# Attention in split float32: the moves of the probabilities issued by ScalarE instead of SyncE

**Profile.** One profiled execution on the slowest core, in us unless ns is written; L12 is line 12 of the kernel. 1 busy time (PEld: TensorE's weight loads), 2 busy tenths in 40 slices (PEclk: granted clock), 3 DMA queues, 4 the chain that ended last, 5 costly groups with the idle time before them and its releaser, 6 DMA issues.

```text
span 712.9 us, 11763 instructions
## 1 busy us (share of the span) xinstructions
PE 705.1 (99%) x3085; PEld 581.0 (81%) x3085; DVE 525.4 (74%) x905; ACT 367.6 (52%) x771; POOL 336.3 (47%) x261
## 2 busy tenths in 40 slices
PE   9899999999999999999999999999999999999998
PEld 6688888888888888888888888888888888888886
DVE  5888677767777777777777677777777776768775
ACT  5466455545544554555455455545544554556441
POOL 4475544454444355444444544554444445355520
PEclk9999999999999999999999999999999999999999
DMA  7999999999999999999999999999999999999934
GB/s 259 307 354 359 311 286 300 309 298 284 311 303 306 306 312 312 286 310 293 292 313 295 292 297 297 326 306 286 303 303 315 286 298 283 276 310 315 299 99 169
DMA packets 115959, 209.69 MB, mean 294 GB/s; under 512 B 12898, under 2 KB 78434, under 8 KB 99816
## 3 DMA queue, kind: packets, MB, share of 16 engines
q1 hardware_dynamic: 115944, 209.52, 95.9%
HBM read 142.36 MB, written 33.55 MB: 247 GB/s over the span
## 4 chain that ended last, share of the span: by engine, by line
PE 95%; DVE 0%; issue 0%; DVEq 0%
PE ps_o L572 48%; PE ps_s L572 47%; DVE k_lo L436 0%; DVE o_sb L486 0%; DVE q_lo L436 0%; DVEq L135 0%
## 5 line engine op out<-in xcount | busy, mean ns | idle before, releaser
L297 POOL TENSOR_TENSOR v_lo<-v_sb,v_hi 128x512 fp32r<-128x512 f32 x128 | 170.1, 1330 | 236.3 <-ACT v_hi L353 236.2
L368 ACT ACTIVATE p_sb<-ps_s,negmax 128x512 f32<-128x512 f32 x128 | 88.0, 688 | 311.3 <-DVE negmax L458 311.3
L290 POOL TENSOR_TENSOR q_sb<-q_sb,bias 128x512 f32<-128x512 f32 x126 | 169.4, 1346 | 111.9 <-DMA q_sb<-in_x_t 108.5
L458 DVE TENSOR_REDUCE negmax<-ps_s 128x1 f32<-128x512 f32 x128 | 88.4, 691 | 141.9 <-PE ps_s L572 141.9
L572 PE MATMUL ps_o<-v_hi,pT_hi 128*128 128x512 f32 x512 | 137.1, 389 | 2.6 <-ACT pT_hi L361 2.6
L572 PE MATMUL ps_s<-k_hi,q_lo 128*128 128x512 f32 x512 | 138.0, 391 | 0.7 <-DVE q_lo L436 0.7
L572 PE MATMUL ps_s<-k_hi,q_hi 128*128 128x512 f32 x512 | 138.0, 391 | 0.0
L572 PE MATMUL ps_s<-k_lo,q_hi 128*128 128x512 f32 x512 | 136.9, 389 | 0.0
L572 PE MATMUL ps_o<-v_lo,pT_hi 128*128 128x512 f32 x512 | 136.9, 389 | 0.0
L572 PE MATMUL ps_o<-v_hi,pT_lo 128*128 128x512 f32 x512 | 136.8, 389 | 0.0
L572 PEld LDWEIGHTS ps_o<-v_hi,pT_hi 128*128 128x128 f32 x512 | 95.9, 188 | 23.2 <-ACT pT_hi L361 3.0
(11 more groups left out here) (31 smaller groups left out, 301.2 us busy)
## 6 DMA issues: line engine op xcount, KB each, us to landing
v_sb<-in_fside SPq DMA_DIRECT2D x32, 1024.0 KB, 8.9
pb_sb<-p_sb SPq DMA_DIRECT2D x512, 64.0 KB, 5.3
x_sb<-in_x SPq DMA_DIRECT2D x32, 1024.0 KB, 8.3
out<-o_sb SPq DMA_DIRECT2D x128, 256.0 KB, 8.6
k_sb<-in_fside_t SPq DMA_DIRECT2D x31, 1024.0 KB, 9.0
q_sb<-in_x_t SPq DMA_DIRECT2D x31, 1024.0 KB, 9.1
bias<-in_embed_rows SPq DMA_DIRECT2D x31, 256.0 KB, 7.5
q_sb<-in_x_first SPq DMA_DIRECT2D x4, 256.0 KB, 4.6
```

The costliest lines, as they stand in the source:

```text
L290: pool.tensor_tensor(tile, tile, rows, ALU.add).then_inc(q_ready, 1)
L297: pool.tensor_tensor(v_lo[:, half, n, :], v_sb[:, half, n, :], v_hi[:, half, n, :].bitcast(F32), ALU.subtract).then_inc(vlo_done, 1)
L368: act.activation(p_sb[:, c % 4, :], ps_s[c % 4][:, :], ACT.Exp, bias=negmax[:, c % 4:c % 4 + 1], accum_out=rowsum[:, c % 4:c % 4 + 1]).the ...
L458: dve.reduce_max(negmax[:, c % 4:c % 4 + 1], ps_s[c % 4][:, :], axis=AX.X, negate=True).then_inc(max_done, 1)
```

**Starting point.**

- median of 3 runs: 715.87 us
- the profiled execution: 714.77 us, span 712.9 us, granted clock 1.000
- TensorE matmul: busy 705.1 us (99%)
- VectorE: busy 525.4 us (74%)
- ScalarE: busy 367.6 us (52%)
- GpSimd: busy 336.3 us (47%)
- DMA, queue q1: 95.9% of the time of 16 engines
- chain that ended last: TensorE 95%
- moves: 512 issues, 64 KB each, median 5.3 us from issue to landing

**Computes.**

```python
# x, f: (32, 512, 512) float32; stages: (32,) integers from 0 to 5; embed: (6, 512)
bias = embed[stages][..., None]
q = x + bias
attn = einsum('bsd,btd->bst', q, f)
attn = softmax(attn, axis=-1)
out = x + einsum('bst,btd->bsd', attn, f)
```

**Modification.** ScalarE issues the four moves of a step, behind its copy of the high part of the transposed probabilities of two steps before and ahead of its copies for keys, queries and values. It waits, as SyncE did, for the transposition that frees the buffer and for the exponential. SyncE keeps loads and stores, in the same order, and loses the waits for the exponential and for the transposition, so its loads in the opening follow each other without waiting for exponentials. The two kinds of DMA are now issued on two engines.

```diff
--- before.py
+++ after.py
@@ -175,12 +175,6 @@
                 if not isinstance(total, int) or total > 0:
                     sp.wait_ge(s, total)
 
-            def move_probabilities(m, c):
-                if exists(m, c):
-                    for a in QUADRANTS:
-                        sp.dma_start(pb_sb[Q * a:Q * a + Q, c % 4, :, :], p_sb[:, c % 4, P * a:P * a + P]
-                                     ).then_inc(moved[c % 4], 16)
-
             def store(m, c):
                 if exists(m, c):
                     sp.dma_start(out[2 * m + c // C, P * (c % C):P * (c % C) + P, :], o_sb[:, c % 4, :]
@@ -209,7 +203,7 @@
             def step(m, c):
 
                 phase = c % C
-                pT_before, exp_now, out_now = count(m, c - 3), count(m, c + 1), count(m, c - LAG_STORE + 1)
+                out_now = count(m, c - LAG_STORE + 1)
                 k_lo_before, q_before = count(m, c + C - 1), count(m, c - 1 + C - FIRST_Q)
                 q_lo_before, v_lo_before = count(m, c + 2), count(m, c + 1)
 
@@ -224,11 +218,6 @@
                     reach(vlo_done, v_lo_before)
                 if exists(m, c - LAG_STORE):
                     reach(out_done, out_now)
-
-                if exists(m, c):
-                    reach(pT_done, pT_before)
-                    reach(exp_done, exp_now)
-                move_probabilities(m, c)
                 load_batch(m, c)
                 store(m, c - LAG_STORE)
 
@@ -242,19 +231,11 @@
                 sp.dma_start(q_sb[:, 0, j, :, :], x_first[j, :, :, :]).then_inc(first_q_loaded[j], 16)
             load(sp, v_sb[:, 0, :, :], f_p, 0, 0, v_loaded[0])
             load(sp, k_sb[:, 1, :, :], f_t, 1, 0, k_loaded[1])
-            sp.wait_ge(exp_done, 1)
-            move_probabilities(0, 0)
             load(sp, q_sb[:, 1, :, :, :].rearrange("p j n s -> p j (n s)"), x_t_rows, 1, 0, q_loaded[1])
             sp.wait_ge(stage_ready, 1)
             load_bias(0, 1)
-            sp.wait_ge(exp_done, 2)
-            move_probabilities(0, 1)
             load(sp, x_sb[:, 0, :, :], x_p, 0, 0, x_loaded[0])
-            sp.wait_ge(exp_done, 3)
-            move_probabilities(0, 2)
             load(sp, v_sb[:, 1, :, :], f_p, 1, 0, v_loaded[1])
-            sp.wait_ge(exp_done, 4)
-            move_probabilities(0, 3)
 
             sp.wait_ge(qlo_done, C)
             load(sp, q_sb[:, 0, :, :, :].rearrange("p j n s -> p j (n s)"), x_t_rows, 2, 0, q_loaded[0])
@@ -368,9 +349,20 @@
                 act.activation(p_sb[:, c % 4, :], ps_s[c % 4][:, :], ACT.Exp, bias=negmax[:, c % 4:c % 4 + 1],
                                accum_out=rowsum[:, c % 4:c % 4 + 1]).then_inc(exp_done, 1)
 
+            def move_probabilities(m, c):
+
+                if not exists(m, c):
+                    return
+                wait(act, pT_done, m, 8, c - 3)
+                wait(act, exp_done, m, 8, c + 1)
+                for a in QUADRANTS:
+                    act.dma_start(pb_sb[Q * a:Q * a + Q, c % 4, :, :], p_sb[:, c % 4, P * a:P * a + P]
+                                  ).then_inc(moved[c % 4], 16)
+
             def step(m, c):
                 exponentials(m, c)
                 high_probabilities(m, c - LAG_PT)
+                move_probabilities(m, c)
                 high_keys(m, c + LEAD_K_HI)
                 high_queries(m, c + LEAD_Q_HI)
                 high_values(m, c + LEAD_V_HI)
@@ -389,30 +381,36 @@
             act.activation(bias[:, 0, 2:, :], ps_bias[:, 2:, :], ACT.Copy).then_inc(bias_loaded[0], 16)
             exponentials(0, 0)
             high_queries(0, 2)
+            move_probabilities(0, 0)
             high_values(0, 0)
             high_values(0, 1)
             high_queries(0, 3)
             exponentials(0, 1)
+            move_probabilities(0, 1)
             high_values(0, 2)
             high_values(0, 3)
             high_keys(0, 4)
             exponentials(0, 2)
             high_probabilities(0, 0)
+            move_probabilities(0, 2)
             high_keys(0, 5)
             high_keys(0, 6)
             exponentials(0, 3)
             high_probabilities(0, 1)
+            move_probabilities(0, 3)
             high_keys(0, 7)
             high_queries(0, 4)
             high_queries(0, 5)
             high_queries(0, 6)
             high_probabilities(0, 2)
             exponentials(0, 4)
+            move_probabilities(0, 4)
             high_queries(0, 7)
             high_values(0, 4)
             high_values(0, 5)
             exponentials(0, 5)
             high_probabilities(0, 3)
+            move_probabilities(0, 5)
             high_values(0, 6)
             high_keys(0, 8)
             high_keys(0, 9)
```

**Effect.** The kernel after takes 787.58 us (median of 4 runs, 774.73 to 791.81), the kernel before 716.10 us (median of 4, 714.42 to 716.68).

A forecast was written before the change was run, and what follows sets the result against it. The prediction took TensorE to bound the kernel before and ScalarE after the change; 715.9 us plus 6 for the loop's steps and 4 for the opening gave 726 us, range 715.5 to 750.

The forecast's parts named there:

- The bound and its change: Between 300 and 600 us: TensorE bounds without idle time at 5.45 us per step; four issues make ScalarE the bound.
- The cost of four issues on ScalarE: Per step in the loop: four issues cost ScalarE 2.58 us as on SyncE, making its step 5.42 us.
- The average step: In the loop: 5.50 us on average against TensorE's 5.45, 0.05 over about 120 steps, a loss of 6 us.
- The opening: Start of the kernel: four sets, about 10 us of issue, lose 4 us after ScalarE's later idle time absorbs the rest.
- off the path: SyncE's removed waiting was said not to set the time, except for the opening's wait of 2.56 us.
- The way to the other side: Issues cost ScalarE almost nothing, moves land sooner, closing the opening's 2.56 us wait: 713 us; faster given 0.08.

**Why the prediction had the direction and not the size.**

**The bound and its change: right in direction, half right in the reason.** The prediction said that TensorE bounds the kernel with no idle time, at 5.45 us per step, and that the four issues would make ScalarE the bound by filling its step. After the change TensorE waits, ScalarE has no idle time but for late transpositions, and the chain that ended last runs mostly through the moves and their issuing. But a full ScalarE was not enough for a loss: filled by copies to 298.87 of 300 us it left the time at 715.36 us (before: 715.62).

**The cost of four issues on ScalarE: right.** It was put at 2.58 us per step, as on SyncE. Measured are 2.56 us between 300 and 600 us (127.5 us over 49.8 steps). They do stop ScalarE's other work: a copy behind the issues starts only when the last one is through. That the number fits so well is partly luck: it is 2.22 us with loads of 256 KB in the loop, and the rest is issues stretched beside the 1 MB loads, for which the prediction named a set of 4.11 us but summed with a set of 2.58.

**The average step: wrong, and this is the step that failed.** It was estimated at 5.50 us from ScalarE's time alone: 2.84 busy, 2.58 of issues, and 0.08 for semaphore waits, the loop's branch and stretched issues. Measured are 6.02 us. ScalarE's own work and its issues sum to 5.43 us (2.87 + 2.56), as forecast, and would just have fitted under 5.45. Missing in the sum were 0.59 us per step (29.5 us over 49.8 steps) in which ScalarE waits for a transposition whose moves have not landed: the prediction had no term for moves that land later. The forecast loss was 6 us in the loop; it is about 56 us (71.5 in all, less 15.9 that stay when the loads in the loop are small).

**Why they land late.** The prediction met the moves' own queue only on its way to the other side, and as a gain, since they no longer stand behind loads of 1 MB. The median landing did fall, from 5.3 to 4.0 us. But between 300 and 600 us the latest landing rose from 7.6 to 12.5 us. With all moves in one queue with the loads it stayed at 7.6 us there even when ScalarE was filled and the moves waited for its copy; with loads of 256 KB it was 3.3 us, in two queues. What fits this is that in one queue a load issued after the moves stays behind them, and in two it does not; the runs show the landings and not this step itself. At 301.33 us one move started that landed 9.75 us later, while SyncE issued loads and stores beside it.

What share the queues get can be estimated from the packets, the pieces in which the profile counts what a DMA engine moves. The moves' queue has 73728 packets, 576 for a step's four moves or 36 on each of 16 DMA engines; the other has 42216, and 69.2% of 16 engines' 790 us over these is 0.207 us each. If the engines took one from each queue in turn, a set of moves beside steady loads would need 36 x 0.207 = 7.5 us for the others' packets and, by the same reckoning with 14.9% and 73728, 0.9 us for its own: 8.4 us for a set. The set of the late move took 12.45 us from the start of its second issue, at 298.63 us, to its landing, so the estimate is of the right size and explains the lateness in part. It is an estimate and not shown by a run. The Trainium skill says, on its page "DMA: Bandwidth & Descriptors" under Queues, rings and completion order, that each DMA engine takes turns between the queues at the granularity of a packet; what it calls a packet holds several descriptors, and may not be what the profile counts. The late landings agree with turns of one kind or the other, and no run here tells them apart. Between 308 and 311 us, just before the late move landed, the two queues kept the 16 engines busy for only 62.5% and 14.0% of the time, so it seems to have waited for some of the engines and not for all (the queue of the loads and stores, then that of the moves: packets, MB, share of the engines' time):

```profile
q1 hardware_dynamic: 76, 0.48, 62.5%
q10 hardware_dynamic: 230, 0.10, 14.0%
```

**The main cause of the loss, and what stands behind it.** The loop loses its time, about 56 of the 71.5 us, because moves in a second queue land late beside the 1 MB loads, and ScalarE waits 0.59 us per step for them; filled by issuing them, it has about 0.02 us per step to make up for it (5.43 against 5.45) and issues later moves late in turn. Each part was taken away:

- with the loads in the loop cut to 256 KB, all issues still on ScalarE, the loop kept TensorE's pace and the kernel took 731.48 us (before: 715.62), where it had lost 71.5 us;
- with two of the four moves issued by SyncE, so that ScalarE kept 1.33 us of idle time per step, the kernel took 714.10 us (before: 715.62);
- with ScalarE about as full (busy 295.96 of 300 us, by copies in place of issues) and the moves behind its copy, but in one queue with the loads, the kernel took 717.35 us (before: 713.91).

The rivals fell as single causes: ScalarE filled by copies to 298.87 of 300 us left the time at 715.36 us, and the moves only ordered behind the copy left it at 713.75. What the comparisons leave open is how much belongs to the landings alone. Issues on ScalarE are also stretched beside the 1 MB loads: one took 2.40 us, and a step spends 2.56 us on them against 2.22 with small loads. These 0.34 us are about what ScalarE had to spare with small loads (0.29 us), so the stretched issues, too, bring it to its limit, and cutting the loads took them away together with the late landings; the copies that filled ScalarE were never stretched so. By the averages ScalarE stays under TensorE's step without the 0.59 us of waits, which is why the landings are named first. All four moves in a second queue that ScalarE does not issue was not tried, nor issuing on ScalarE with the moves ahead of its copy, so how much the passing on of lateness adds is not known.

**The opening: undersized, for a reason of its own.** It was put at 4 us, for about 10 us of issues (four sets; the diff puts six there) that ScalarE could not wholly absorb. It costs about 16 us (15.9 with small loads in the loop; with the opening of before put back the kernel took 772.11 us instead of 787.58, one run). SyncE's waits for exponentials, which the prediction called off the path, had kept three loads of 1 MB behind the moves; without them the loads are issued at 6.19, 8.02 and 8.54 us, ahead of the first moves. These, issued at 12.88 us, have not all landed until 27.9 us, TensorE waits 9.01 us, and its granted clock is 0.83 between 20 and 60 us. Putting the opening back brought back the waits and the one queue together, so which of them does it is argued from the order of the loads and not shown.

**The way to the other side: it did not happen.** It needed issues that cost ScalarE almost nothing and moves that land sooner. The issues cost 2.56 us per step, and the moves that matter landed later.

**What to carry to other kernels.**

Small transfers that another engine waits for can land later at worst in a queue of their own than in one queue with the bulk loads (12.5 us against 7.6 here, between 300 and 600 us), though the median gets better; it is the latest landing that counts. Before an engine is given DMAs to issue, add its work and the issues (here 2.56 us for four beside loads of 1 MB, 2.22 beside small ones): what is left of the step is all that it has to absorb a late transfer. With about 0.02 us left, 0.59 us per step of waits came through; with 1.33 us none did. A wait that looks idle can be what spaces loads from urgent transfers, so see what it orders before taking it away.

**What the runs showed of the hardware.**

- Issuing a DMA holds back ScalarE's compute as long as it lasts: 0.55 us at least, 0.63 in the median and 2.40 at most for a move of 64 KB, as on SyncE in the kernel before (0.55, 0.61 and 2.26).
- Issues took longer beside bulk loads: between 300 and 600 us the longest of ScalarE's took 2.40 us beside loads of 1 MB, and 0.67 us beside loads of 256 KB.
- An engine at 99.6% busy (298.87 of 300 us) bounded nothing, as a step of its stream took 5.31 us without a pause (from 303.59 to 308.90 us) against TensorE's 5.45; the share alone does not tell.
- After 9.01 us without work the granted clock of TensorE fell to the lower of its two levels, 1.2 GHz: four matmuls took 2.07 us instead of 1.07; it rose, fell again behind 2.14 us of idle time, and four took 1.07 us again from 41.74 us on. Short idle times went both ways: behind 2.56 us, in the kernel before, four took 1.20 us and the granted clock stayed at 1.00, and behind 2.60 us, with ScalarE filled and one queue, four took 2.07 us and the granted clock was 0.50 for 6 us.
